# Cross attention: the last copy of turned probabilities one maximum earlier; one-head attention: query times key bias as a summed product on VectorE

## The edit

Part one, in the 16-head layer: VectorE's list has `turned(i - 1, 7)` ahead of `rowmax(i, 2)` instead of behind it. Part two, in the one-head layer: the two one-column products leave `qproj`; VectorE multiplies `h` by a row of key weights, held on all partitions, and sums over the 256 columns in one instruction, and ScalarE reads that sum for `cq`. The row is made once, in `weight_product`, and copied from PSUM by `weight_product_out`.

```diff
@@ cross_heads, vector, body
                 rowmax(i, 0)
                 rowmax(i, 1)
-                rowmax(i, 2)
             if tail:
                 turned(i - 1, 7)
             if mid:
+                rowmax(i, 2)
                 rowmax(i, 3)
                 turned(i, 0)
@@ cross_heads, vector, finish
             rowmax(i, 1)
+            turned(i - 1, 7)
             rowmax(i, 2)
-            turned(i - 1, 7)
             rowmax(i, 3)
@@ cross_single, weight_product
-        for m in range(HALF):
-            for c in range(HALF):
-                eng.matmul(ps[:, bank, 257 + m:258 + m], wqT[:, c, m * P:(m + 1) * P], bqk[:, 2 + c:3 + c],
-                           start=(c == 0), stop=(c == 1))
+        for c in range(HALF):
+            eng.matmul(ps[:, bank + 1, 0:DIM], bqk[:, 2 + c:3 + c].to_broadcast([P, P]), wqT[:, c, :],
+                       start=(c == 0), stop=(c == 1))
@@ cross_single, weight_product_out
-        eng.activation(kv[:, :], ps[:, bank, 257:259], ACT.Copy)
+        eng.activation(kvrow[:, :], ps[:, bank + 1, 0:DIM], ACT.Copy)
@@ cross_single, tensor, qproj
             for c in range(HALF):
-                eng.matmul(ps[:, QB, 0:P], A[:, c, :], hT[:, u, c, :], start=(c == 0), stop=(c == 1))
-            for c in range(HALF):
-                ins = eng.matmul(ps[:, QB, P:P + 1], hT[:, u, c, :], kv[:, c:c + 1],
-                                 start=(c == 0), stop=(c == 1))
+                ins = eng.matmul(ps[:, QB, 0:P], A[:, c, :], hT[:, u, c, :], start=(c == 0), stop=(c == 1))
             ins.then_inc(d_q, 1)
@@ cross_single, vector
+        def key_bias(i, u, r):
+            if known(i, 1):
+                eng.wait_ge(d_sev, 2)
+            eng.wait_ge(g["ln_h"], base + i + 1)
+            reach(eng, d_qe, 2 * (i - R) + 2)
+            eng.scalar_tensor_tensor(out=hk[:, :], in0=g["h"][:, u, :], scalar=1.0, in1=kvrow[:, :], op0=ALU.mult,
+                                     op1=ALU.mult, accum_out=hkv[:, r, :]).then_inc(d_hk, 1)
+
@@ cross_single, vector, body
+            if isinstance(i, int) and i == -3:
+                key_bias(0, 0, 0)
             if within(i, -2, last - 3):
                 ln_dve2(eng, L, i + 3, 1 - u)
+                key_bias(i + 3, 1 - u, (r + 3) % R)
@@ cross_single, scalar, q_out
             reach(eng, d_off, i - 1)
-            eng.activation(cq[:, u, :], ps[:, QB, P:P + 1], ACT.Identity, bias=qk0[:, :]).then_inc(d_qe, 1)
+            eng.wait_ge(d_hk, i + 1)
+            eng.activation(cq[:, u, :], hkv[:, r, :], ACT.Identity, bias=qk0[:, :]).then_inc(d_qe, 1)
```

More of the change, by code:

```diff
@@ L1821, in cross_single @@
     A = sb("A4", [P, HALF, CDIM])
-    qb = sb("qb4", [P, 1]); kv = sb("kv4", [P, HALF]); qk0 = sb("qk04", [P, 1])
+    qb = sb("qb4", [P, 1]); kvrow = sb("kvrow4", [P, DIM]); hk = sb("hk4", [P, DIM]); qk0 = sb("qk04", [P, 1])
     Q = sb("Q4", [P, 2, P])
-    cq = sb("cq4", [P, 2, 1])
+    cq = sb("cq4", [P, 2, 1]); hkv = sb("hkv4", [P, R, 1])
     mx = sb("mx4", [P, 2, 1]); top = sb("top4", [P, 2, 1]); off = sb("off4", [P, 2, 1])
@@ L1835, in cross_single @@
     d_set = sem(n + "set"); d_sev = sem(n + "sev")
-    d_q = sem(n + "q"); d_qe = sem(n + "qe"); d_s = sem(n + "s"); d_max = sem(n + "max")
+    d_hk = sem(n + "hk"); d_q = sem(n + "q"); d_qe = sem(n + "qe"); d_s = sem(n + "s"); d_max = sem(n + "max")
     d_top = sem(n + "top"); d_off = sem(n + "off"); d_exp = sem(n + "exp"); d_t = sem(n + "t"); d_te = sem(n + "te")
@@ L2076, in scalar, with q_out @@
         g["give"](eng, "scalar")
-        def q_out(i, u):
+        def q_out(i, u, r):
             eng.wait_ge(d_q, i + 1)
@@ L2109, in body @@
             if within(i, -1, last - 1):
-                q_out(i + 1, 1 - u)
+                q_out(i + 1, 1 - u, (r + 1) % R)
             if within(i, 1, last + 1):
```

## The computation

```python
def _L0_xattn_ref(x, z, Wq, Wkv, Wo):            # 16 heads, 256 keys each sequence
    ...
    attn = jnp.einsum('bqhd,bkhd->bhqk', Q, K) * SCALE
    attn = jax.nn.softmax(attn, axis=-1)
    O = jnp.einsum('bhqk,bkhd->bqhd', attn, V).reshape(B, xN, DIM)
    return O @ Wo.T

def _L1_xattn_ref(query, key, value, Wq, bq, Wk, bk, Wv, bv):   # one head
    q = jnp.einsum('bld,de->ble', query, Wq) + bq
    k = jnp.einsum('bld,de->ble', key, Wk) + bk
    ...
    scores = jnp.einsum('bqe,bke->bqk', q, k)
    attn = jax.nn.softmax(scores, axis=-1)
    ...

x = x + _L0_xattn_ref(_layernorm(x, axis=-1), ctx_512, ...)
x = x + _L0_attn_ref(...)
x = x + _L0_ffn_ref(...)
x = x + _L1_xattn_ref(_layernorm(x, axis=-1), ctx_512, ctx_512, ...)
x = x + _L1_attn_ref(...)
x = x + _L1_ffn_ref(...)
```

## The kernel as it stood

| | before |
|---|---|
| time, median of 3 runs | 1271.08 us |
| profiled execution, its own time | 1269.69 us |
| span in its trace | 1267.7 us |
| granted TensorE clock, mean | 0.995 |
| TensorE products busy | 1192.1 us, 94% |
| VectorE busy | 811.6 us, 64% |
| ScalarE busy | 642.3 us, 51% |
| GpSimd busy | 558.4 us, 44% |
| stretch 204 to 264 us (16-head layer): TensorE, VectorE busy | 56.32, 48.49 us of 60 |
| stretch 490 to 547 us (one-head layer): TensorE, VectorE busy | 56.59, 35.20 us of 57 |

### Its profile

The page is one execution under the profiler, slowest core; times in us unless marked ns, Lnnn a source line. Parts: engine busy times, 40 slices in busy tenths (PEclk is TensorE's granted clock), DMA queues, the critical chain, the costliest instruction groups (busy, mean ns, idle before and its releaser), DMA issues.

```text
span 1267.7 us, 30321 instructions
## 1 busy us (share of the span) xinstructions
PE 1192.1 (94%) x9828; PEld 943.1 (74%) x9828; DVE 811.6 (64%) x1773; ACT 642.3 (51%) x1394; POOL 558.4 (44%) x833
## 2 busy tenths in 40 slices
PE   6899999989998878988999999999999999999998
PEld 5677777767775546877776888888888888888886
DVE  4688888867776887658999784444444544444444
ACT  5766666644444887545556434433334334334342
POOL 2244444567775444458886323233232233232332
PEclk9999999999998999999999999999999999999999
DMA  8100000000000000200000234333333433333331
GB/s 284 59 25 17 17 17 8 1 2 2 0 0 19 15 1 26 75 26 2 0 0 1 76 104 133 104 104 111 116 109 110 133 116 105 109 105 116 114 105 63
DMA packets 34041, 80.13 MB, mean 63 GB/s; under 512 B 4416, under 2 KB 12096, under 8 KB 33984
## 3 DMA queue, kind: packets, MB, share of 16 engines
q1 hardware_dynamic: 32800, 78.09, 18.6%
q10 hardware_dynamic: 1184, 1.31, 0.3%
HBM read 77.03 MB, written 2.36 MB: 63 GB/s over the span
## 4 chain that ended last, share of the span: by engine, by line
PE 78%; DVE 8%; issue 5%; POOL 4%; ACT 4%; DMA 0%; DVEq 0%; POOLq 0%; ACTq 0%; SPq 0%
PE ps L2434 10%; PE ps L2435 10%; PE ps L2433 10%; PE ps L2516 5%; PE ps L2515 5%; PE ps L2517 5%; PE ps L444 4%; PE ps L1095 3%; PE ps L459 3%; PE ps L432 3%; PE ps L1086 2%; PE ps L1074 2%; PE ps L1065 2%; PE ps L1102 2%; POOL Sm L1406 2%
## 5 line engine op out<-in xcount | busy, mean ns | idle before, releaser
L2802 POOL TENSOR_TENSOR sw<-sg,wb 128x512 f32<-128x512 f32 x136 | 176.4, 1297 | 386.7 <-ACT sg L2626 352.8
L2705 DVE TENSOR_TENSOR a<-sw,ps 128x512 f32<-128x512 f32 x136 | 93.5, 687 | 224.7 <-POOL sw L2802 224.4
L2631 ACT ACTIVATE ah<-a 128x512 fp32r<-128x512 f32 x136 | 86.0, 632 | 290.8 <-DVE a L2705 268.5
L2433 PE MATMUL ps<-Hh,wh 128*128 128x512 f32 x544 | 215.8, 397 | 0.2 <-DVE a L2705 0.2
L2434 PE MATMUL ps<-Hl,wh 128*128 128x512 f32 x544 | 214.8, 395 | 0.0
L2435 PE MATMUL ps<-Hh,wl 128*128 128x512 f32 x544 | 214.7, 395 | 0.0
L2709 DVE TENSOR_TENSOR al<-a,ah 128x512 fp32r<-128x512 f32 x136 | 95.6, 703 | 62.5 <-ACT ah L2631 59.3
L760 ACT ACTIVATE Pr<-ps,mx 128x256 f32<-128x256 f32 x256 | 104.0, 479 | 60.9 <-DVE mx L629 56.3
L2433 PEld LDWEIGHTS ps<-Hh,wh 128*128 128x128 f32 x544 | 102.1, 188 | 25.5 <-issue 1.3
L2435 PEld LDWEIGHTS ps<-Hh,wl 128*128 128x128 f32 x544 | 102.0, 188 | 25.0
L2434 PEld LDWEIGHTS ps<-Hl,wh 128*128 128x128 f32 x544 | 102.2, 188 | 23.7
(11 more groups left out here) (238 smaller groups left out, 2488.0 us busy)
## 6 DMA issues: line engine op xcount, KB each, us to landing
wb<-token_weights SPq DMA_DIRECT2D x64, 512.0 KB, 3.6
raw<-in_ew SPq DMA_DIRECT2D x66, 384.0 KB, 3.0
cT<-in_ctxT SPq DMA_DIRECT2D x16, 256.0 KB, 2.6
cx<-in_ctxT SPq DMA_DIRECT2D x15, 256.0 KB, 2.6
X<-in_x SPq DMA_DIRECT2D x1, 1536.0 KB, 7.3
wqkv<-in_wqkv SPq DMA_DIRECT2D x2, 768.0 KB, 5.3
raw3g<-in_wg SPq DMA_DIRECT2D x1, 1024.0 KB, 5.0
raw3u<-in_wu SPq DMA_DIRECT2D x1, 1024.0 KB, 7.1
```

The costliest lines, as they stand in the source:

```text
L2433: eng.matmul(ps[:, bank, :], wh[:, u, w], HhT[:, c, cols], start=(c == 0), stop=False)
L2705: eng.tensor_tensor(a[:, tt, :], sw[:, tt, :], ps[:, UB[tt], :], ALU.mult).then_inc(m_a, 1)
L2802: eng.tensor_tensor(sw[:, tt, :], sg[:, tt, :], wb[:, u, tt * UT:(tt + 1) * UT], ALU.mult).then_inc(m_sw, 1)
```

## Timing with the edit

The kernel now needs 1.0% less time.

The changed kernel took 1258.22 us, the median of 4 runs, against 1271.03 us before; the ratio is 0.9895, with a 95% interval of 0.9873 to 0.9917. One of the four runs was a slow one of 2308.43 us, which is in that median and not in the ratio; the other three took 1256.66 to 1259.14 us, with a median of 1257.31 us. The profiled execution has a span of 1255.5 us against 1267.7 us, so 12.2 us went in the trace. Busy time moved as the change says: TensorE 1184.3 us (1192.1 before), VectorE 819.8 us (811.6 before).

What follows compares the result with a forecast made beforehand. The prediction took TensorE to bound both layers that the change touches. From 1271.1 us it subtracted 7.5 and 5.5 us to get 1258 us, then took 1259 us, range 1254 to 1265 us.

Steps and rivals of the forecast that it cites:

- The earlier copy: 16-head layer: copy moved ahead of one maximum lets TensorE go on sooner, 0.5 us a tile over 15 tiles, 7.5 us.
- The worry that the next wait stands close behind: Both layers: some of either gain may meet the next wait, so 1259 us was taken instead of 1258 us.
- The one-column products: One-head layer: they hold TensorE 0.37 us a tile; without them 5.5 us is gained over 15 tiles.
- VectorE's idle time takes the multiplication in: One-head layer: 0.71 us idle before the key copy absorbs 0.47 us, perhaps 0.2 us more for the sum.
- The strongest way to the other side: One-head layer: 2.5 us multiplication makes VectorE's chain 5.1 us against TensorE's 3.8; 1284 us; chance of slower 0.03.

## Afterwards

### Why the prediction was right

The predicted time was 1259 us, from 7.5 us in the 16-head layer and 5.5 us in the one-head layer, with 1254 to 1265 us as the range; the kernel took 1258.22 us. The cause is TensorE in both layers: in the 16-head layer its wait for VectorE's copy of the last turned probabilities fell by 0.60 us a tile, and in the one-head layer it no longer makes two one-column products, which held it for 0.40 us a tile, while VectorE's new work stays off the path.

**The earlier copy, counted 0.5 us over 15 tiles.** Right in its mechanism, 0.1 us too small on the tile. The tile went from 15.23 to 14.63 us, and the first scores of the second layer came 8.2 us sooner. The copy now starts 0.06 us after the transposes that it reads, instead of 0.64 us. Thirteen waits went from the list, not 15. With the earlier copy as the only change the kernel took 1261.92 us. That each maximum in front of the copy costs its own length was shown by putting one more there: the wait grew from 0.57 to 1.17 us and the layer took 8.4 us longer (the kernel took 1282.99 us). The worry that the next wait stands close behind came out in two ways. The next transposes still start 0.15 us after the copy's end, so some 0.13 us a tile of the wait is left. And with the copy one more maximum sooner, the value projection waits 1.00 us in 14 tiles for a key copy on ScalarE, and the kernel takes 1271.55 us.

**The one-column products, counted 0.37 us over 15 tiles, 5.5 us.** The steady tile fell by 0.40 us (3.78 to 3.38 us), eleven times, 4.4 us. The tiles of the opening and the end gave 0.31 and 0.41 us and took back 0.35 us once; sum 4.8 us up to the last projection, 5.2 us up to the last value product. With two such products put back and VectorE's multiplication kept, the tile was 3.78 us again.

**VectorE's idle time takes the multiplication in, "so it should set nothing".** It holds for the steady tiles: with the product left out altogether the tile is 3.38 us as well, and the kernel takes 1257.84 us. But the size was wrong. I took 0.47 us from the row of the multiplication into the residual, perhaps 0.2 us more for the sum. The sum costs 0.08 us; the multiplication costs 0.42 us alone and 0.72 to 0.87 us in the tiles where it starts behind GpSimd's residual addition. VectorE was busy 21.08 of 33 us in the steady tiles before and 30.26 of 33 us after. In its chain the step from the normalised tile to the next statistics grew from 0.33 us (519.55 to 519.88 us before) to 1.20 us (508.94 to 510.14 us), by 0.87 us; of the 1.26 us that VectorE had idle in a tile (0.71 + 0.55 us), 0.40 us went with the shorter tile, so 0.86 us was there. By these rows of one tile nothing was left; a second multiplication, which adds 0.34 us, made VectorE set the pace at 3.59 us a tile, 0.21 us more, which puts the reserve at 0.13 us. And once, in the opening, TensorE waited 0.58 us for VectorE's late key copy. The forecast was nearer to its limit than it said.

**The strongest way to the other side, a multiplication of 2.5 us.** The direction was the right one to fear, but the price was far from it: the multiplication took 0.87 us at most.

**What the sum left out.** By milestones the two layers give 8.2 + 5.2 = 13.4 us, the trace 12.2 us. Between the one-head layer and the experts 1.2 us went back, in a stretch that the change does not touch: TensorE's granted clock was at half there for some 3.4 us, in this trace and not at that place in the one before (below). So the terms were off by +0.7 and -0.3 us, and a clock that nobody had reckoned with took 1.2 us. That the total came within 1 us of the forecast is in part luck: runs of the kernel before alone spread over 5.6 us on one chip (1268.12 to 1273.71 us).

### What to carry to other kernels

When an engine with a fixed order of work copies out a single buffer that the bound engine needs back, put that copy right behind the moment its input is ready, and no sooner: work that another engine waits for must not be pushed behind a copy that cannot start yet. When work moves from the bound engine to one with room, cost it by a row with the same sources, look at what runs on the neighbouring engine at that moment, and compare the whole sum with the new, shorter tile: here VectorE had 1.26 us idle a tile, 0.40 us of it went with the shorter tile, and the work took 0.87 us by the rows of one tile. Judge such a change by the steady tile and by milestones, since whole times carry clock changes of a microsecond that lie elsewhere.

### What the runs showed of the hardware

**VectorE beside GpSimd.** The same multiplication of 128x256 from two SBUF tensors took 0.42 us in the tiles before GpSimd's residual additions begin, and 0.72 to 0.87 us when it started while GpSimd's 128x256 addition was running; it was 0.42 us in all 16 tiles once that addition was left out. In the changed kernel, and in the one with the multiplication later, it then ended some 0.28 us after the addition did (509.49 + 0.72 against 509.20 + 0.73; 507.04 + 0.62 against 506.64 + 0.74), wherever it had started. Once it was the first of the two, at 492.94 us: there it kept 0.42 us, and the addition, which started at 492.95 us, took 1.00 us, against 0.73 us in most tiles. The multiplication into the residual (L2044), which has one source in PSUM, did not grow: 0.47 us. The Trainium skill, SBUF — State Buffer, "Who interferes with whom", says that a VectorE instruction with two SBUF inputs contends with a GpSimd instruction that reads SBUF, and that the one that starts second is blocked. The trace agrees: in each of these tiles the one that started second took longer than it does alone.

**The granted clock after a layer change.** In the stretch behind the one-head layer two kernels with the same work and the same idle time there, the changed one and the one with the product left out, were granted different clocks. The windows of the changed kernel (busy us of PE, PEld, DVE, ACT and POOL with instructions, then the granted clock, DMA share and GB/s):

```profile
551.30:552.30 1.00, 0.50 (x8) 0.04 (x4) 0.91 (x4) 0.00 (x0) 0.78 (x1) 1.00 0.09 23
552.30:553.30 1.00, 0.00 (x0) 0.00 (x0) 0.96 (x2) 0.63 (x1) 1.00 (x3) 1.00 0.00 0
...
554.30:555.30 1.00, 1.00 (x6) 1.00 (x6) 0.26 (x2) 0.48 (x2) 1.00 (x2) 0.50 0.00 0
```

and the same place with the product left out:

```profile
552.10:553.10 1.00, 0.51 (x8) 0.06 (x4) 0.92 (x4) 0.00 (x0) 0.77 (x1) 1.00 0.10 26
553.10:554.10 1.00, 0.00 (x0) 0.00 (x0) 0.95 (x2) 0.63 (x1) 1.00 (x3) 1.00 0.00 0
...
555.10:556.10 1.00, 1.00 (x12) 1.00 (x10) 0.27 (x2) 0.43 (x2) 1.00 (x2) 1.00 0.00 0
```

In both TensorE had been idle 1.57 us for an exponential of the next layer. In the changed kernel it then ran at 0.50 (the 1.2 GHz level) for some three microseconds, with half the products in a slice, in the other kernel at 1.00. The stretch from the last value product to the first expert product was 122.0 us in the changed kernel and 122.1 us with the product on VectorE alone, both with the drop, and 120.8 us with the product left out. The traces of all twelve kernels of this document have the same idle time there and divide in the same way: in six the clock falls to half at this place for some 3.4 us, and the stretch takes 121.9 to 122.1 us; in the other six, the kernel before among them, it does not, and the stretch takes 120.3 to 120.8 us. So the price of one such drop is shown, 1.1 to 1.8 us, and its cause is not: why the same idle time halves the clock in some and not in others was not tried and stays open.
